# A lookup kernel: a twelfth table for three blocks, twenty samples multiplied four at a time, TensorE's program aligned

### What is the reference?

```python
e = jnp.stack([tbl_0[ids[:, 0]], ..., tbl_26[ids[:, 26]]], axis=1)   # 512 x 27 x 128
dot = jnp.einsum('bnd,bmd->bnm', e, e)
z = dot.reshape(512, 27 * 27)[:, pairs i < j]                          # 512 x 351
h = jnp.concatenate([z, dense_ctx], axis=1)                            # 512 x 367
h = jnp.maximum(h @ W_top1 + b_top1, 0.0)                              # 512
h = jnp.maximum(h @ W_top2 + b_top2, 0.0)                              # 256
y = h @ W_top3                                                         # 512 x 1
```

### What does the change do?

1. The twelfth small table is looked up by one-hot columns for three blocks instead of two (384 columns instead of 256), so 61 gathers are left.
2. `et` gets a pitch of 32 numbers per sample instead of 27, cleared for the last block, and the samples are dealt anew to the four quarters of the output (`AT`, `SAMPLE`; the host orders the ids by it).
3. In the last block, 20 of 128 samples are multiplied four at a time: one matmul of 128 rows by 104 columns gives the four products on its diagonal, and what lies off it is written over by the products that follow.
4. `pe.addr_align(256, max_nops=0)` places TensorE's next instruction on a boundary of 256 instruction slots, ahead of the last turned group.
5. TensorE's order changes: a block's layer 1 comes in smaller parts, layers 2 and 3 of the second and third block move behind products or transposes, and three matmuls that only fill time are gone. ScalarE's and VectorE's orders follow.
6. Layer 3 gives its result as one row instead of one column, so the store leaves from one partition. `zt` is copied in three pieces instead of two. `dots` and `h1t` lie in space of other tiles.

```diff
-COLS = [slice(0, BATCH)] * (NS - 1) + [slice(2 * P, BATCH)]
+COLS = [slice(0, BATCH)] * (NS - 1) + [slice(P, BATCH)]
-GATHERED = [NB + 1] * 2 + [NB] * 2
+GATHERED = [NB + 1] + [NB] * 3
-FILL = 2, 1
+PITCH = 32
+AT = [[4 * (g - g % 4) + (g - s) % 4 * 4 + s for g in range(LANES)] for s in range(QUADS)]
+SAMPLE = [s * LANES + g for e in range(P) for s in range(QUADS) for g in range(LANES) if AT[s][g] == e]
+DIAGONALS = 5
-        et = sb("et", [P, BATCH, NF])
+        et = sb("et", [P, BATCH, PITCH])
-            sp.dma_start(out.rearrange("(p c) o -> p (c o)", c=BLOCKS), y[:, :]).then_inc(y_out, 16)
+            sp.dma_start(out.rearrange("b o -> o b"), y[:, :, :].rearrange("o p c -> o (p c)")).then_inc(y_out, 16)
+            nc.vector.memset(et[:, BATCH - P:BATCH, NF:PITCH], 0.0).then_inc(et_cleared, 1)
+            def diagonal_dots(c):
+                enter_block(c)
+                pe.wait_ge(et_cleared, 1)
+                for n in range(DIAGONALS):
+                    g, b = 4 * n, c * P + AT[0][4 * n]
+                    nc.tensor.matmul(
+                        gram[:, g // 16, g % 16 * ND:(g % 16 + QUADS) * ND],
+                        et[:, b:b + QUADS, :].rearrange("p b f -> p (b f)"), et[:, b:b + QUADS, 1:NF],
+                        start=True, stop=True)
-                        b = c * P + s * LANES + g
+                        if g < 4 * diagonals and g % 4 == s:
+                            continue
+                        b = c * P + AT[s][g]
...
             look_up_run(LAST, 0)
-            transpose_group(1, 3)
             some_dots(0, 0)
             look_up_run(LAST, 1)
             some_dots(0, 1)
+            transpose_group(1, 3)
+            some_dots(0, 2)
             transpose_group(2, 0)
-            some_dots(0, 2)
+            look_up_run(LAST, 2)
             some_dots(0, 3)
-            look_up_run(LAST, 2)
...
+            layer_3(0)
             transpose_group(2, 3)
-            layer_3(0)
             layer_1(1, 0)
             some_dots(2, 0)
-            layer_1(1, 1)
+            layer_1_part(1, 2)
             some_dots(2, 1)
+            layer_1_part(1, 3)
+            some_dots(2, 2)
             layer_2(1, 0)
-            some_dots(2, 2)
+            some_dots(2, 3)
             layer_2(1, 1)
-            some_dots(2, 3)
-            layer_3(1)
             transpose_group(3, 0)
             transpose_group(3, 1)
             transpose_z(2)
+            layer_3(1)
             transpose_group(3, 2)
             layer_1(2, 0)
-            layer_1(2, 1)
+            layer_1_part(2, 2)
+            pe.addr_align(256, max_nops=0)
             transpose_group(3, 3)
+            layer_1_part(2, 3)
+            diagonal_dots(3)
+            for quarter in range(4):
+                some_dots(3, quarter, DIAGONALS)
             layer_2(2, 0)
-            for quarter in range(4):
-                some_dots(3, quarter)
             layer_2(2, 1)
-            keep_busy(FILL[0])
             transpose_z(3)
             layer_3(2)
-            keep_busy(FILL[1])
             layer_1(3, 0)
```

More of the change, by code:

```diff
@@ L115, in build @@
         square = sb("square", [TP, 2, BATCH])
+        dots = raw[:, 0, 0:ND * LANES].rearrange("p (j l) -> p j l", l=LANES)
+        h1t = square[:, 0, :].rearrange("p (m b) -> p m b", b=P)
         negrow = sb("negrow", [TP, len(KINDS), MAXCH])
@@ L119, in build @@
         upper = sb("upper", [P, FOLDS, NF])
-        got = sb("got", [P, BLOCKS, NB + 1, D])
-        et = sb("et", [P, BATCH, NF])
-        dots = sb("dots", [P, ND, LANES])
+        got = sb("got", [P, sum(GATHERED), D])
+        et = sb("et", [P, BATCH, PITCH])
         z = sb("z", [P, BLOCKS, ZW])
         zt = sb("zt", [P, len(KCH), P])
-        h1t = sb("h1t", [P, H1 // P, P])
         h2t = sb("h2t", [P, H2 // P, P])
-        y = sb("y", [P, BLOCKS])
+        y = sb("y", [1, P, BLOCKS])
         w1s = sb("w1s", [P, len(KCH), H1])
@@ L146, in look_up_bank @@
         def look_up_bank(t):
-            return hid[1][:, 0, :] if t == LAST else emb[USE[t] % EBANKS][:, :]
+            return hid[1][:, :, :].rearrange("p i m -> p (i m)")[:, 0:WIDTH[t]] if t == LAST else emb[USE[t] % EBANKS][:, :]
         def uses_copied(engine, uses):
@@ L156, in uses_copied @@
             if zs:
-                engine.wait_ge(zt_copied, 2 * zs)
+                engine.wait_ge(zt_copied, len(KCH) * zs)
         def z_lines(c):
@@ L167, in build @@
         filled, consts, rows_made = sem("filled"), sem("consts"), sem("rows_made")
-        gram_cleared = sem("gram_cleared")
+        gram_cleared, et_cleared = sem("gram_cleared"), sem("et_cleared")
         hi_made, lo_made = sem("hi_made"), sem("lo_made")
@@ L223, in _ @@
                     for q in slots:
-                        pool.indirect_dma_start(got[:, c, q, :], None, tables[ORDER[q]][:, :],
+                        pool.indirect_dma_start(got[:, sum(GATHERED[:c]) + q, :], None, tables[ORDER[q]][:, :],
                                                 bass.IndirectOffsetOnAxis(idx[:, c, ORDER[q]:ORDER[q] + 1], 0)
@@ L297, in _ @@
             copy_group(2, 0)
+            copy_small(LAST)
             fold_first(0)
-            copy_small(LAST)
             copy_group(2, 1)
@@ L307, in _ @@
             relu_1(1, 1)
+            fold_first(2)
             relu_2(1)
-            fold_first(2)
             copy_group(3, 0)
             copy_group(3, 1)
+            relu_1(2, 0)
             copy_group(3, 2)
-            relu_1(2, 0)
             relu_1(2, 1)
@@ L352, in copy_y @@
                 dve.wait_ge(y_full, c + 1)
-                nc.vector.tensor_copy(y[:, c:c + 1], tail[:, H2:H2 + 1]).then_inc(y_copied, 1)
+                nc.vector.tensor_copy(y[:, :, c], tail[0:1, H2:H2 + P]).then_inc(y_copied, 1)
             def make_z(c):
@@ L374, in copy_zt @@
                 zbank = emb[USE[f"z{c}"] % EBANKS]
[L375 to L379, removed]
+                for n, (k, rows) in enumerate(KCH):
+                    nc.vector.tensor_copy(zt[0:rows, n, :], zbank[0:rows, n * P:(n + 1) * P]).then_inc(zt_copied, 1)
             dve.wait_ge(consts, 2)
@@ L390, in _ @@
             copy_y(0)
+            make_z(2)
             relu_2_high(1)
-            make_z(2)
+            copy_zt(2)
             copy_y(1)
-            copy_zt(2)
             copy_last_group(3)
@@ L432, in transpose_group, with enter_block, some_dots @@
                 for i, q in enumerate(GROUPS[c][g]):
-                    last = nc.tensor.transpose(emb[n % EBANKS][:, i * P:(i + 1) * P], got[:, c, q, :],
+                    last = nc.tensor.transpose(emb[n % EBANKS][:, i * P:(i + 1) * P], got[:, sum(GATHERED[:c]) + q, :],
                                                ident[:, :])
                 last.then_inc(emb_full, 1)
[L437 to L443, removed]
+            def enter_block(c):
+                uses_copied(pe, BLOCK_USES[c])
+                if c == 1:
+                    pe.wait_ge(last_copied, 1)
+                if c:
+                    pe.wait_ge(dots_made, 2 * c)
+            def diagonal_dots(c):
[7 more added lines that the diff above has]
+                        start=True, stop=True)
+            def some_dots(c, quarter, diagonals=0):
+                if quarter == 0 and not diagonals:
+                    enter_block(c)
                 for g in range(quarter * LANES // 4, (quarter + 1) * LANES // 4):
                     for s in range(QUADS):
-                        b = c * P + s * LANES + g
+                        if g < 4 * diagonals and g % 4 == s:
+                            continue
+                        b = c * P + AT[s][g]
                         last = nc.tensor.matmul(
@@ L463, in transpose_z, with layer_1_part @@
                 last.then_inc(zt_full, 1)
[L465 to L468, removed]
+            def layer_1_part(c, m):
+                half, i = divmod(m, 2)
+                if c and i == 0:
                     pe.wait_ge(h1_made, 2 * (c - 1) + half + 1)
@@ L471, in layer_1 @@
                         pe.wait_ge(h2_high_made, c)
[L472 to L479, removed]
+                for n, (k, rows) in enumerate(KCH):
+                    if m == 0:
+                        pe.wait_ge(zt_copied, len(KCH) * c + n + 1)
+                    last = nc.tensor.matmul(hid[half][:, i, 0:P], w1s[0:rows, n, m * P:(m + 1) * P],
+                                            zt[0:rows, n, :], start=(n == 0), stop=(n == len(KCH) - 1))
+                if i == 1:
+                    last.then_inc(h1_full, 1)
+            def layer_1(c, half):
+                layer_1_part(c, 2 * half)
+                layer_1_part(c, 2 * half + 1)
             def layer_2(c, half):
@@ L494, in layer_3 @@
                     pe.wait_ge((h2_made, h2_high_made)[k], c + 1)
-                    last = nc.tensor.matmul(tail[:, H2:H2 + 1], h2t[:, k, :], w3s[:, k:k + 1],
+                    last = nc.tensor.matmul(tail[0:1, H2:H2 + P], w3s[:, k:k + 1], h2t[:, k, :],
```

(6 more changed lines are left out.)

### What did one profiled run look like?

One profiled execution on the slowest core, in us unless ns is written; L12 is line 12 of the kernel. 1 busy time (PEld: TensorE's weight loads), 2 busy tenths in 40 slices (PEclk: granted clock), 3 DMA queues, 4 the chain that ended last, 5 costly groups with the idle time before them and its releaser, 6 DMA issues.

```text
span 109.9 us, 3496 instructions
## 1 busy us (share of the span) xinstructions
PE 94.3 (86%) x1485; PEld 78.2 (71%) x1485; DVE 64.2 (58%) x169; ACT 63.4 (58%) x102; POOL 71.4 (65%) x74
## 2 busy tenths in 40 slices
PE   0079999999899998998999966989999969928992
PEld 0057776778688886786889754879988849826991
DVE  3097989999989979999996016007400450206201
ACT  5084999999999999996876205214230154102130
POOL 7788777787778788788777777777777771000000
PEclk9999999999999999999999999999999999999999
DMA  1689769996866978711112212112111120000000
GB/s 37 225 260 342 275 175 356 338 359 220 275 162 205 264 194 260 272 54 48 31 40 54 73 52 54 54 54 70 49 54 54 54 69 27 6 0 6 0 6 4
DMA packets 7920, 14.09 MB, mean 128 GB/s; under 512 B 2688, under 2 KB 4992, under 8 KB 7904
## 3 DMA queue, kind: packets, MB, share of 16 engines
q1 hardware_dynamic: 5920, 9.80, 28.0%
q0 software_dynamic: 1984, 4.07, 12.5%
HBM read 13.85 MB, written 0.00 MB: 126 GB/s over the span
## 4 chain that ended last, share of the span: by engine, by line
POOL 60%; issue 19%; PE 12%; DMA 3%; DVE 2%; POOLq 1%; ACT 0%; DVEq 0%
POOL got L224 59%; PE hid L477 5%; DMA got<-in_tbl,idx 3%; PE gram L447 2%; PE tail L487 1%; PE hid L487 1%; POOLq L99 1%; PE emb L433 1%; PE tail L495 1%; DVE dots L363 1%; DVE z L369 1%; POOL upper L218 1%; PE emb L461 0%; ACT z L269 0%; DVE h2t L344 0%
## 5 line engine op out<-in xcount | busy, mean ns | idle before, releaser
L224 POOL DMA_INDIRECT got<-in_tbl,idx x62 | 69.5, 1120 | 18.8 <-issue 18.8
L338 DVE TENSOR_SCALAR hot<-sids,rowid 128x512 fp32r<-128x512 int16 (+1 forms) x86 | 37.1, 468 | 3.3 <-DMA sids<-in_small_ids 3.3
L417 PE MATMUL emb<-hot,hi 128*128 128x512 f32 x94 | 29.4, 425 | 7.2 <-ACT hi L235 6.1
L417 PEld LDWEIGHTS emb<-hot,hi 128*128 128x128 f32 x94 | 17.9, 199 | 13.6 <-issue 6.0
L422 PE MATMUL emb<-hot,lo 128*128 128x512 f32 x94 | 26.6, 401 | 0.0
L332 DVE TENSOR_TENSOR lo<-raw,hi 128x256 fp32r<-128x256 f32 x52 | 21.2, 416 | 2.7 <-ACT hi L235 2.7
L422 PEld LDWEIGHTS emb<-hot,lo 128*128 128x128 f32 x94 | 18.2, 194 | 3.8
L235 ACT ACTIVATE hi<-raw 128x1024 fp32r<-128x1024 f32 (+3 forms) x14 | 14.5, 1038 | 5.1 <-DMA raw<-in_small 5.1
L447 PE MATMUL gram<-et 128*26 128x26 f32 x1024 | 13.0, 191 | 4.6 <-issue 3.7
L447 PEld LDWEIGHTS gram<-et 128*26 128x26 f32 x1024 | 10.6, 103 | 7.1 <-issue 5.2
L240 ACT ACTIVATE et<-emb 128x512 f32<-128x512 f32 x11 | 13.5, 1223 | 2.8 <-PE emb L422 2.8
(11 more groups left out here) (34 smaller groups left out, 48.6 us busy)
## 6 DMA issues: line engine op xcount, KB each, us to landing
raw<-in_small SPq DMA_DIRECT2D x7, 512.0 KB, 6.5
raw<-in_small SPq DMA_DIRECT2D x4, 640.0 KB, 5.6
sids<-in_small_ids SPq DMA_DIRECT2D x12, 128.0 KB, 4.6
got<-in_tbl,idx POOLq DMA_INDIRECT x62, 4.4
w1s<-in_w SPq DMA_DIRECT2D x1, 768.0 KB, 7.1
w2s<-in_w SPq DMA_DIRECT2D x1, 512.0 KB, 8.5
raw<-in_small SPq DMA_DIRECT2D x2, 128.0 KB, 3.8
raw<-in_small SPq DMA_DIRECT2D x1, 256.0 KB, 4.0
```

The source lines that it names most:

```text
L224: pool.indirect_dma_start(got[:, c, q, :], None, tables[ORDER[q]][:, :], bass.IndirectOffsetOnAxis(idx[:, c, ORDER[q]:ORDER[q] + 1], 0)).t ...
L338: nc.vector.tensor_scalar(hot[:, n % HOTS, 0:WIDTH[t]], sids[:, t % RAWS, COLS[t]], rowid[:, KINDS.index(CHUNKS[t]), ch:ch + 1], None, ALU ...
L417: nc.tensor.matmul(bank, hi[:, t % SPLITS, ch * D:(ch + 1) * D], hot[:, (DONE[t] - CHUNKS[t] + ch) % HOTS, 0:WIDTH[t]], start=(ch == 0), s ...
```

### How long did it take before?

| what | value |
|---|---|
| time, median of 3 (lowest to highest) | 112.34 us (111.73 to 112.46) |
| the profiled execution: its time, its span | 111.66 us, 109.9 us |
| TensorE matmul busy (share of the span) | 94.3 us (86%) |
| TensorE weight load busy | 78.2 us (71%) |
| VectorE, ScalarE busy | 64.2 us (58%), 63.4 us (58%) |
| GpSimd busy, nearly all of it the gathers | 71.4 us (65%) |
| granted TensorE clock | 9 tenths or more in all 40 slices |
| instruction queue q8 | 12 packets, 0.20 MB |
| chain that ended last | GpSimd 60%, issue 19%, TensorE 12%, DMA 3%, VectorE 2% |

### Faster or slower?

The edit saved 1.6% of the run time.

The kernel after took 109.95 us (median of 20, 109.19 to 112.01), the kernel before 111.74 us (median of 20 on the same chips): ratio 0.9837, 95% interval 0.9806 to 0.9867, faster by 1.6%. The profiled execution took 109.91 us with a span of 108.1 us, against 109.9 us of span before: 1.8 us less. The granted clock is 1.00 in both.

The account below looks back on a forecast made before the run. Near the end TensorE's own program was taken to bound the kernel, then one chain to the store. Terms 0.8 + 0.3 + 1.5 - 0.1 = 2.5 us took 112.34 to 109.8 us, range 108.4 to 111.8 us.

Parts of the forecast that it names:

- The standstill among the products: Last block's products: TensorE's 2.32 us without shown wait, read as waiting for program, keeps 0.8 us, so 1.5 us go.
- Fifteen matmuls fewer: Last block's products: fifteen of 128 matmuls go, at (1.61 + 0.87) / 128 us each, saving about 0.3 us.
- The first half of the third block's layer 2: Ahead of the last block's products: 0.45 + 0.45 us leave the path, counted as 0.8 us since VectorE's copy may show.
- The wider twelfth table: TensorE: 1.2 us more over twenty products; 0.9 us of layer 2 leaving and smaller transposes leave 0.1 us of cost.
- The dropped gather: Gathers: the one that is dropped takes nothing off the path by itself.
- The strongest case for a slower kernel: ScalarE's eleven strided copies: a 128-byte pitch costs 0.41 us more each, 4.5 us together, giving 114.3 us; no own chance given.

### Why was the prediction right in the time and partly wrong in its terms?

The forecast was 109.8 us in a range of 108.4 to 111.8; 109.95 us were measured. It had 2.5 us of gain, and 1.8 us came, in the medians and in the two spans. That the time was hit all but exactly is luck in part: the sum started from 112.34 us, the median of three executions, where twenty gave 111.74, and this nearly cancels the 0.7 us of gain too many.

The main cause is shown. In the kernel before, the last block's 128 small products stand still for 2.32 us in the middle, waiting for the next piece of TensorE's program; in the kernel after they don't stand still at all, and the products take 3.20 instead of 4.77 us, 1.57 of the 1.80 us. A piece is 256 instruction slots, and 64 small products, 256 instructions, run in about 1.2 us. But in the four profiles with a standstill of over 2 us among the products, the piece that was waited for began 3.58, 3.39, 3.73 and 3.40 us after the piece before it (the earlier border counted back by 128 matmul records). The traces hold the transfer itself, one packet of 16 KB in the instruction queue q8 for each piece. In the kernel before it runs from 95.60 to 96.84 us, begins 0.9 us after the piece before was entered, and the products go on at 98.31 us; in the other three profiles the packet begins 0.9 to 1.1 us after that entry, takes 1.1 to 1.4 us, and the products go on 1.2 to 1.3 us after its end. So of two borders close together the second is waited for.

The change starts a piece just ahead of the last turned group (`pe.addr_align`) and issues 60 instructions fewer in the products, so that the next border falls where the following piece is ready, and the one after that behind the products, between the turnings of z, where 0.35 us of waiting show. Both halves are needed. With the alignment alone taken out of the kernel after, a standstill of 2.14 us came back 88.5 samples into the products, where a count of slots had put it at 89, and the kernel took 112.76 us. With all samples multiplied one by one but the alignment kept, two standstills came, 0.62 and 2.46 us, with just 256 instructions between them, and it took 113.51 us. With the alignment alone put into the kernel before, the standstill moved from sample 89 to 121, measured 2.14 us, and the kernel took 113.26 us against 112.1. In the profiles of these three runs a part of the loss is a lower clock behind the standstill, which is told at the end.

The Trainium skill bears on this: "Runtime: NRT & Kernel Launch", section "Instruction fetch mechanics", says that the program is refilled in blocks of 256 instructions, the next fetched while the current one runs. The 256 instructions between the two standstills agree. The same section calls the cost of a border mostly hidden; here it was 2.1 to 2.5 us on the path, so the measurement decides: in these traces it is hidden only where a block's instructions take longer than the 3.4 to 3.7 us to the next one.

Term by term:

- *The standstill among the products: 1.5 of 2.32 us go, 0.8 us remain.* Right in cause, near in size, wrong in place. None remains among the products. But 0.28 us stand at the aligned place, ahead of the last turned group, and 0.35 us between the turnings of z, where a later border now falls: 0.63 us. The second pause is nearly all of the 0.38 us by which the stretch from the products to layer 1 of the last block grew.
- *Fifteen matmuls fewer save 0.3 us.* Wrong, and the step that cost the forecast most. I left out that the five wide products, which take the place of twenty small ones, are slower. They take 1.26 us; the twenty samples one by one would take (4.77 - 2.32) x 20 / 128 = 0.38 us. So four at a time costs TensorE about 0.9 us instead of saving 0.3. The wide products are there to save instruction slots, not time: without them the products stand still again and the kernel takes 3.6 us more; with eight instead of five the products take 0.48 us longer and the pause in the turning of z goes, and the time stays where it is.
- *The first half of the third block's layer 2, moved behind the last block's products, saves 0.8 us.* Mis-sized: the stretch from the third block's layer 1 to the products got 0.33 us shorter, 3.67 instead of 4.00 us. The 0.28 us pause at the aligned place lies in this stretch, so 0.61 us is what came without it. No run moved layer 2 alone.
- *The wider twelfth table costs 1.2 us, and the moved layer 2 and a smaller turned group pay for nearly all of it.* The price was right (0.24 us in four products). The net up to the third block's layer 1 was 0.21 us less, not 0.1 us more. What pays is TensorE's idle time: from 57.6 us to there its pauses of over 0.15 us add up to 3.40 us before and 1.70 us after, and of these 1.77 and 0.57 us have no wait shown, as among the products. The prediction didn't count such standstills in the middle of the kernel.
- *The dropped gather takes nothing off the path by itself.* Not settled. In the kernel before, TensorE waited 0.28 us for a gather ahead of the third block's layer 1, and in the kernel after it doesn't wait for one. With the 62nd gather put back, that gather had landed 0.33 us or more before the last turned group began in both profiles, but the time (ratio to the kernel before 0.9898, 0.983 to 0.9966) leaves room for a part of the gain. And with 61 gathers but no alignment, TensorE waited 0.34 us for the last of them, so the gathers end close to where they would set the pace.
- *The end of the kernel.* I didn't count it. The result copied on one partition takes 0.37 instead of 0.16 us, and the store from one partition ends 0.30 us sooner: nearly even.
- *The strongest case for a slower kernel, ScalarE's copies slowed by a third by the pitch of 128 bytes.* It didn't happen: the eleven strided copies took 1129 ns instead of 1223.

### What carries over to other kernels?

Where one engine runs hundreds of tiny instructions in a row and stands still with no wait shown, count instructions between the standstills, and look whether a packet of the instruction queue ends shortly before the engine goes on. If the count is the size of a piece of program, here 256, what helped here was fewer instructions in that stretch together with borders moved to places where the next piece had come or nearly so. The alignment alone only moved the standstill in the kernel before; check where the next two borders fall. An operation that does more per instruction can be worth it although it is slower, and its price must then be taken at its own size, not by the mean of the small ones.

### What did the runs show that I had not expected?

The granted clock fell behind the standstills of three experiments: to 0.50 of 2.4 GHz, the lower level of 1.2 GHz, from 99.4 to 105.0 us without the wide products, and to 0.55 on average from 99.4 to 103.2 us without the alignment and from 99.4 to 103.0 us in the kernel before with the alignment. With the twelfth table for two blocks it fell to 0.61 from 67.4 to 71.4 us in one profile, behind a wait of 1.15 us for VectorE. The 2.32 us standstill in the profile of the kernel before and a wait of 1.13 us for VectorE in that of the kernel after were followed by no fall. Where the clock fell behind the products, the way from them to the last layer 1 took 4.44 and 5.30 us instead of 3.51, and 4.08 instead of 3.13, so about 1 to 2 us more. That the standstill brings the fall isn't shown; what decides it wasn't tried. Of 24 executions of the kernel before that were timed beside the experiments, 13 have a mean granted clock under 0.99, and of 20 of the kernel after one. So the change may also have made such falls rarer, which a pair of profiles, both at 1.00, can't show.

ScalarE's copies into rows of 128 bytes were quicker than into rows of 108 bytes: 1132 instead of 1222 ns (median) for single numbers 512 times, 586 instead of 670 ns for groups of four; VectorE's copy of groups of three stayed, 558 and 552 ns. The Trainium skill's "SBUF — State Buffer", section "Door 1: The DMA port swizzle (why `[64,N]` ≈ `[32,N]`)", says that each crossing into a new 16-byte line costs. For groups of four that agrees in direction, since at a pitch of 108 bytes a group's 16 bytes can lie across two lines and at 128 they do not. The single numbers, each in a line of its own at either pitch, gained as much, so that rule doesn't account for all of it.
